# Inverse transform folded: cosine and sine sums over half of the positions, joined by ACT and VectorE

## The chip, the cores and the metric

One Trainium2 chip. The program runs on all 8 cores, each with its own 4 of the 32 samples and no exchange between cores. The metric is the device time of the slowest core. A core has TensorE (PE, matmuls into 8 banks of PSUM), VectorE (DVE), ScalarE (ACT), GpSimd (POOL, which cannot reach PSUM) and SyncE (SP, which issues DMAs here). Each engine works off its own list in order; semaphores tie the lists together.

## The reference

```python
def rpe_net(idx, ...): ...                        # positional network, gives the lag filter a
u = silu(x @ Wu.T + bu);  v = silu(x @ Wv.T + bv)
y = rfft(v, 2n, axis=2) * rfft(a, 2n, axis=1)     # convolution over the sequence by frequency
out = irfft(y, 2n, axis=2)[:, :, :n, :]
attn = u * out @ Wo.T + bo
...
hidden = relu(einsum('td,edf->etf', xf, W1) + b1) # all 8 experts, then weighted by top-2 gates
eout = einsum('etf,efd->etd', hidden, W2) + b2
```

Around it: a token mixing convolution (128 taps, depthwise) first, h = h + attn(layernorm(h)), then h = h + experts(layernorm(h)). Everything is float32. A sample has n = 248 positions left, 128 features and 384 channels of u and v.

## The kernel before, in words

A core holds 4 samples in 2 groups (t) of 2; a group is 496 tokens, and the tokens of a sample are laid in two halves of 124, the second in reverse order. The Fourier transforms are matmuls against tables. For precision most products are done in three matmuls of a high and a low part: high by high, high by low, low by high, each operand split into a part that the array takes exactly and the rest. ACT mostly makes the high part by a copy, and DVE, POOL or an accumulating DMA makes the low part by a subtraction.

The forward transform of a sample b (`forward(b)`) leaves cosine sums (m = 0, 1) and sine sums (m = 2, 3) of 124 frequencies each. DVE multiplies them by the filter's spectrum (`products`, `sums`) into yc and ys; ACT copies their high parts (`y_high`), and the low parts y_lo come from DVE (`first_low`) for the cosines of samples 0 and 1 and from POOL (`low_y`) for the rest. The inverse (`inverse(b, k, c)`, lines 625 to 641) takes y as the weights: for k = 0 the cosines, for k = 1 the sines, and for each of 3 chunks c of 128 channels it adds 6 matmuls of 248 columns of the table `inv_hl` into bank 4 + c, half b % 2. So a sample has 36 of them and all four 144. When both samples of a group are in, DVE multiplies each bank by u (`gated`, L1303) into y_sb, and PE projects y_sb by wo (`prep_att`, L651), in fp32, two records a chunk. The steps after it (bias and residual, centring, variance, normalising, gate, top-2, `prep_h2` to `prep_turn`) prepare the group for the experts.

PE's list is written out by hand. Around the first group it is: forward(1), inverse(0), forward(2), inverse(1), prep_att(0), forward(3), prep_xc(0), inverse(2) with prep_var(0) and prep_rb(0) in it, the k = 0 half of inverse(3), and then the expert loop: 64 steps (t, k), each an up matmul group (L772 to L776, 3 of 496 columns) and, 4 steps later, a down group (L794, L795, L816). In the loop's steps 3 to 5 stand the remaining three pieces of inverse(3), and in step 14 prep_att(1). In each step ACT makes hid and hid_hi and DVE hid_lo; a hid buffer is free after three steps.

Between these, ACT splits the expert weights (w1_high, w2_high), and DVE and POOL have their shares; the second half of w2 is split by POOL inside the loop, where POOL also adds each expert's scaled output. The inverse table is loaded by two DMAs from POOL's queue once the lag spectrum is done.

Of the kernel before, what the change touches and what calls it, by code (L numbers as in the profile page):

```python
# [50 lines left out]
def build(nc, x, start, lagw, uv, uv_first, wo, rows, w1, w2, lag_dft, fwd_parts, inv_parts, out):  # L51
    comb_dram = nc.dram_tensor("comb_dram", [T, NE * GROUPS, HALF], F32).ap()

    with ExitStack() as ctx:
        def sem(name):
            return ctx.enter_context(nc.semaphore(name))
# [29 lines left out]
        lag_table = in_sbuf(raw)("lag_table", [HALF, LF, 2 * FREQ])  # L86
        t_fold = in_sbuf(raw)("t_fold", [HALF, 2, LF, P])
        raw.close()
        inv_hl = sb("inv_hl", [HALF, MF, 2 * LO], F32R)
        yc, ys = sb("yc", [HALF, 2, CH]), sb("ys", [HALF, 2, CH])  # L90
        PR = 4
        pr = [sb(f"pr{r}", [HALF, 2, CH]) for r in range(PR - 1)]
# [55 lines left out]
        def second_weights(half):  # L148
# [95 lines left out]
        top_steps, route_steps, comb_done, combT, cT_done = (  # L244
            sem(n) for n in ("top_steps", "route_steps", "comb_done", "combT", "cT_done"))
        comb_stored = sem("comb_stored")
        CB_PARTS = 4
        CE = NE // CB_PARTS
        cb_in = [sem(f"cb_in{h}") for h in range(CB_PARTS)]
# [21 lines left out]
        def half_of(h):  # L271

            return slice(LO * h, LO * h + LO)

        def last_down(h):

# [60 lines left out]
        def _(pool):  # L337
# [83 lines left out]

            pool.wait_ge(g_mm, 2)
            for rows_of in (slice(0, EVEN_ROWS), slice(EVEN_ROWS, HALF)):
                pool.dma_start(inv_hl[rows_of], inv_parts[rows_of]).then_inc(inv_in, 16)
            pool.wait_ge(rows_in, 16)
            pool.wait_ge(spec_done, 1)
            pool.tensor_tensor(spec[0:1, 0], spec[0:1, 0], row_sb[0:1, R_BR:R_BR + CH], ALU.add).then_inc(spec_bias, 1)
# [13 lines left out]
            low_y(2, 1)  # L441
            low_w2(0)
            low_w1(3)
            low_y(3, 0)
            low_w2(1)
            low_y(3, 1)

            def add(t, e):
                pool.wait_ge(scaled_done, NE * t + e + 1)
# [11 lines left out]
        def _(pe):  # L461
# [159 lines left out]
            def inverse(b, k, c):  # L621

                t, half = b // NB, b % NB
                if b == 0 and k == 0:

                    if c == 0:
                        pe.wait_ge(inv_in, 32)
                    pe.wait_ge(u_act, U_BEFORE[c])
                if c == 0:
                    pe.wait_ge(ylo_done, 2 * b + k + 1)  # L630
                if t > 0 and half == 0 and k == 0:
                    pe.wait_ge(y_done, MC * (t - 1) + c + 1)
                o = bank[4 + c][:, LO * half:LO * half + LO]
                for m in (2 * k, 2 * k + 1):
                    hi, lo = (inv_hl[:, m, LO * p:LO * p + LO] for p in range(2))
                    yh, yl = y_hi[b % 2][:, m, P * c:P * c + P], y_lo[b % 2][:, m, P * c:P * c + P]
                    pe.matmul(o, yh, hi, start=m == 0, stop=False, skip_group_check=True)  # L637
                    pe.matmul(o, yh, lo, start=False, stop=False, skip_group_check=True)  # L638
                    mm = pe.matmul(o, yl, hi, start=False, stop=m == MF - 1, skip_group_check=True)  # L639
                if k == 1:  # L640
                    mm.then_inc(inv_mm, 1)

# [207 lines left out]
        def _(act):  # L850
# [140 lines left out]
            def prep_sq(t):  # L991
# [3 lines left out]
                act.activation(sq2[:], AT[:, 0:TOK], ACT.Square).then_inc(sq2_done, 1)  # L995
                act.activation(xc2[:], AT[:, 0:TOK], ACT.Copy).then_inc(xc2_done, 1)

            def prep_rstd(t):

                act.wait_ge(var2, t + 1)  # L1000
                act.activation(rs_l[:], AT[0:HALF, 0:GROUPS], ACT.Ln, bias=eps_col[0:HALF]).then_inc(rs2_log, 1)
                act.wait_ge(rs2_log, t + 1)
                act.activation(rs_y[:], rs_l[:], ACT.Exp, scale=-0.5).then_inc(rs2_exp, 1)
# [9 lines left out]
            def w2_high(e):  # L1013
                if e == 0:
                    act.wait_ge(w2_in[0], 16)
                act.activation(w2_hi[0][:, e], w2_raw[0][:, e], ACT.Copy)
                act.activation(w2_lo[0][:, e], w2_raw[0][:, e], ACT.Copy, scale=-1.0).then_inc(w2_neg_done, 1)
# [16 lines left out]
            w1_high(5)  # L1034
            eo_high(3)
            w2_high(0)
            w1_high(6)
            w2_high(1)
            y_high(2, 0)
# [4 lines left out]
            y_high(3, 0)  # L1044
            w2_high(2)
            prep_hi(0)
            w2_high(3)
            y_high(3, 1)

            def hidden(j):  # L1050

# [12 lines left out]
            for t in range(T):  # L1064
                for k in range(NE * FC):
                    if t == 0:
                        if k == 2:
                            prep_exp(0)
                        if k == 20:
                            prep_sq(1)  # L1070
                        if k == 23:
                            prep_rstd(1)
                        if k == 28:
                            prep_hi(1)
                    elif k == 0:
                        prep_exp(1)

                    j = NE * FC * t + k
                    hidden(j)
                    if j > 0:  # L1080
                        hidden_hi(j - 1)
# [3 lines left out]
        def _(dve):  # L1085
# [210 lines left out]
                dve.tensor_tensor(y_lo[b][:, 0:2], yc[:], y_hi[b][:, 0:2].bitcast(F32), ALU.subtract  # L1296
                                  ).then_inc(ylo_done, 1)

            def gated(t, c):
                dve.wait_ge(inv_mm, MC * (NB * t + NB - 1) + c + 1)  # L1300
                if t > 0:
                    dve.wait_ge(att_done, t)
                dve.tensor_tensor(y_sb[:, c], bank[4 + c][:, 0:TOK], u[t][:, c], ALU.mult).then_inc(y_done, 1)  # L1303

            def prep_h2(t):
                dve.wait_ge(att_done, t + 1)
# [95 lines left out]
            first_low(1)  # L1402
            products(2)
            for c in range(MC):
                gated(0, c)
            sums(2)
            prep_h2(0)
            products(3)
# [1 line left out]
            prep_rstd(0)  # L1410
            product_sum(3, 1)
            prep_xn(0)
            prep_lo(0)

            def scale(t, e):
                dve.wait_ge(down_mm, NE * FC * t + FC * e + FC)
# [6 lines left out]
            for t in range(T):  # L1423
                for k in range(NE * FC):
                    if t == 0:
# [4 lines left out]
                            prep_comb(0)  # L1430
                        if k == 2:
                            prep_turn(0)
                        if 9 <= k < 9 + MC:
                            gated(1, k - 9)
                        if k == 15:
                            prep_h2(1)
                        if k == 22:
# [115 lines left out]
```

## Time and profile before

| | us |
|---|---|
| median of 3 timed runs | 167.98 (167.22 to 168.93) |
| profiled execution | 167.61 |
| its span, slowest core (0) | 165.8 |
| spans of the other cores | 164.5 to 165.0 |
| PE busy | 160.1 (97%), 814 matmuls |
| weight loads (PEld) busy | 132.5 (80%) |
| DVE / ACT / POOL busy | 128.0 / 127.2 / 73.9 |
| inverse matmuls L637, L638, L639 | 48 each, mean 302, 278, 277 ns |

How to read it: matmuls overlap one another, so the mean of one (302 ns) is not its cost; the step from the start of one to the start of the next is. An engine's busy share says little where the engines wait for each other in turn; what counts is who ends a wait of PE.

### The profile page before, as it was taken

Reading aid. Unit: us, or ns where it says so; the run is one execution under the profiler, and the core shown is the slowest. Engines: PE = TensorE matmul, PEld = TensorE weight load, DVE = VectorE, ACT = ScalarE, POOL = GpSimd, SP = SyncE. Lnnn points to the kernel's source line nnn. Section 1 sums busy time; section 2 is a strip of 40 time slices with the busy share of each in tenths; the row PEclk is TensorE's granted clock in tenths of the full one; section 3 lists DMA queues with packets and bytes.
Section 4 is the critical chain, followed back from the end, with each engine's and each line's share of the span. In section 5 each row is a group of like instructions: output and inputs, shape, how many; then the busy total and the mean of one; then the engine's idle time right before and its main releaser. Section 6 shows DMA issues by size and latency. Waiting matters only on the chain.

```text
span 165.8 us, 2580 instructions; the slowest of 8 cores (164.5 to 165.8 us)
## 1 busy us (share of the span) xinstructions
PE 160.1 (97%) x814; PEld 132.5 (80%) x814; DVE 128.0 (77%) x261; ACT 127.2 (77%) x232; POOL 73.9 (45%) x71
## 2 busy tenths in 40 slices
PE   7899999999999999899999999999999999999991
PEld 7446798999997898688877878788888888888890
DVE  6887888696999997764794956989886776596763
ACT  3565768999997764868874878697988888899960
POOL 7589502263566872600288275343034321434142
PEclk9999999999999999999999999999999999999999
DMA  5946759999053599743830000000004830000001
GB/s 74 236 162 142 168 105 298 286 250 241 0 93 48 112 236 196 127 83 67 291 138 0 0 2 0 0 0 4 0 4 78 326 149 4 2 0 0 0 0 61
DMA packets 5603, 16.52 MB, mean 100 GB/s; under 512 B 1119, under 2 KB 2017, under 8 KB 5334
## 3 DMA queue, kind: packets, MB, share of 16 engines
q1 hardware_dynamic: 4096, 11.14, 23.7%
q0 software_dynamic: 1488, 5.21, 16.4%
q8 instruction: 6, 0.10, 0.2%
q14 instruction: 7, 0.06, 0.1%
q10 hardware_dynamic: 6, 0.01, 0.0%
HBM read 15.23 MB, written 0.54 MB: 95 GB/s over the span
## 4 chain that ended last, share of the span: by engine, by line
PE 89%; DVE 4%; POOL 2%; DMA 1%; issue 1%; ACT 1%; DVEq 0%
PE ps L795 9%; PE ps L794 9%; PE ps L772 8%; PE ps L776 8%; PE ps L773 8%; PE ps L816 8%; PE ps L651 3%; PE ps L464 3%; PE ps L466 3%; PE ps L465 3%; PE ps L637 3%; PE ps L488 2%; PE ps L638 2%; PE ps L639 2%; PE ps L494 2%; DVE ys L1280 2%
## 5 line engine op out<-in xcount | busy, mean ns | idle before, releaser
L1454 DVE TENSOR_TENSOR hid_lo<-hid,hid_hi 128x496 fp32r<-128x496 f32 x64 | 49.6, 777 | 21.7 <-ACT hid_hi L1062 21.3
L1056 ACT ACTIVATE hid<-ps,start_sb 128x496 f32<-128x496 f32 x64 | 43.1, 674 | 14.8 <-PE ps L776 12.2
L452 POOL TENSOR_TENSOR h<-h,scaled 128x496 f32<-128x496 f32 x15 | 25.1, 1677 | 58.5 <-DVE scaled L1420 58.5
L1062 ACT ACTIVATE hid_hi<-hid 128x496 fp32r<-128x496 f32 x64 | 39.1, 611 | 0.5
L772 PE MATMUL ps<-hl,w_hi 128*128 128x496 f32 x64 | 26.2, 410 | 0.0
L794 PE MATMUL ps<-hid_hi,w_hi 128*128 128x496 f32 (+1 forms) x68 | 25.5, 375 | 0.0
L795 PE MATMUL ps<-hid_hi,w_lo 128*128 128x496 f32 (+1 forms) x68 | 25.4, 374 | 0.0
L776 PE MATMUL ps<-hl,w_hi 128*128 128x496 f32 x64 | 24.9, 390 | 0.0
L773 PE MATMUL ps<-hl,w_lo 128*128 128x496 f32 x64 | 24.7, 387 | 0.0
L816 PE MATMUL ps<-hid_lo,w_hi 128*128 128x496 f32 x60 | 23.2, 386 | 0.0
L637 PE MATMUL ps<-inv_hl,y_hi 124*128 124x248 f32 x48 | 14.5, 302 | 0.6 <-POOL y_lo L418 0.6
L794 PEld LDWEIGHTS ps<-hid_hi,w_hi 128*128 128x128 f32 x68 | 12.8, 188 | 2.3
L795 PEld LDWEIGHTS ps<-hid_hi,w_lo 128*128 128x128 f32 x68 | 12.8, 188 | 2.3
L772 PEld LDWEIGHTS ps<-hl,w_hi 128*128 128x128 f32 x64 | 12.0, 188 | 2.8 <-issue 0.5
L776 PEld LDWEIGHTS ps<-hl,w_hi 128*128 128x128 f32 x64 | 12.0, 188 | 2.7 <-DVE hl L1330 0.4
L773 PEld LDWEIGHTS ps<-hl,w_lo 128*128 128x128 f32 x64 | 12.1, 188 | 2.6 <-issue 0.7
L638 PE MATMUL ps<-inv_hl,y_hi 124*128 124x248 f32 x48 | 13.3, 278 | 0.0
L639 PE MATMUL ps<-inv_hl,y_lo 124*128 124x248 f32 x48 | 13.3, 277 | 0.0
L816 PEld LDWEIGHTS ps<-hid_lo,w_hi 128*128 128x128 f32 x60 | 11.3, 188 | 2.2
L1420 DVE SCALAR_TENSOR_TENSOR scaled<-ps,start_sb,cb 128x496 f32<-128x496 f32 x15 | 10.9, 728 | 1.2 <-DMA cb<-comb_dram 1.2
L637 PEld LDWEIGHTS ps<-inv_hl,y_hi 124*128 124x128 f32 x48 | 9.0, 188 | 1.9 <-POOL y_lo L418 1.3
L418 POOL TENSOR_TENSOR y_lo<-ys,y_hi 124x768 fp32r<-124x768 f32 x4 | 7.6, 1912 | 5.4 <-ACT y_hi L989 4.3
(207 smaller groups left out, 326.9 us busy)
## 6 DMA issues: line engine op xcount, KB each, us to landing
cb<-comb_dram SPq DMA_DIRECT2D x8, 496.0 KB, 7.7
w_lo<-w POOLq DMA_DIRECT2D x6, 512.0 KB, 6.8
w_raw<-w SPq DMA_DIRECT2D x4, 512.0 KB, 7.7
w_raw<-w SPq DMA_DIRECT2D x2, 1024.0 KB, 7.7
inv_hl<-inv_parts POOLq DMA_DIRECT2D x1, 868.0 KB, 9.6
xt<-x_t SPq DMA_DIRECT2D x2, 375.0 KB, 6.6
lag_table<-lag_dft SPq DMA_DIRECT2D x1, 480.5 KB
fwd_hl<-fwd_parts POOLq DMA_DIRECT2D x1, 480.5 KB, 4.9
```

What stands on the lines that cost most here:

```text
L452: pool.tensor_tensor(h2[t][:], h2[t][:], scaled[e % 2][:], ALU.add).then_inc(added, 1)
L637: pe.matmul(o, yh, hi, start=m == 0, stop=False, skip_group_check=True)
L638: pe.matmul(o, yh, lo, start=False, stop=False, skip_group_check=True)
L772: pe.matmul(o, w1_hi[:, e, w], hl3[t][:, 0], start=True, stop=False)
L773: pe.matmul(o, w1_lo[:, e, w], hl3[t][:, 0], start=False, stop=False)
L776: pe.matmul(o, w1_hi[:, e, w], hl3[t][:, 1], start=False, stop=True).then_inc(up_mm, 1)
L794: pe.matmul(o, w_hi, a, start=f == 0, stop=False)
L795: pe.matmul(o, w_lo, a, start=False, stop=False)
L816: pe.matmul(DOWN[e % 2][:, 0:TOK], w_hi, hid_lo[k % NR][:], start=False, stop=f == FC - 1).then_inc(down_mm, 1)
L1056: act.activation(hid[j % NH][:], bank[k % 2][:, 0:TOK], ACT.Relu, bias=col(C_B1 + k)).then_inc(hid_r, 1)
L1062: act.activation(hid_hi[j % NR][:], hid[j % NH][:], ACT.Copy).then_inc(hid_h, 1)
L1454: dve.tensor_tensor(hid_lo[k % NR][:], hid[j % NH][:], hid_hi[k % NR][:].bitcast(F32), ALU.subtract).then_inc(hid_l, 1)
```

## The change

The positions of a sample lie symmetrically around its centre, so for position l and its mirror the cosine sums are equal and the sine sums are opposite. The changed kernel computes both sums for one half of the positions only: the three products of the cosines go to the first 124 columns of the sample's place in the bank, those of the sines to the second 124. FOLDED = (0, 1) turns it on for both groups. Only the first 124 columns of each row of the table are used, and the load brings only those. The number of matmuls and their weights stay; the moving side has 124 columns instead of 248.

The halves are then joined. For each bank ACT copies the sine sums of the two samples once as they are and once negated (`odd_halves`, two operations of 2 x 124 elements) into the buffer xc2 or sq2, in turn; DVE adds the cosine sums, read twice from PSUM, into y_sb (`join`), and then multiplies by u in place (`gated_join`). For group 0, ACT's three pairs stand after w2_high(0), and DVE's operations where `gated` stood. For group 1, ACT's pairs stand in steps 5, 6 and 8 of the expert loop, the joins one step later and the multiplies two steps later, where before `gated` stood in steps 9 to 11.

Apart from that, the two low parts of sample 3 move from POOL to DVE, and ACT's y_high(3, 1) now stands ahead of w2_high(3).

```diff
--- before.py
+++ after.py
@@ -86,7 +86,8 @@
         lag_table = in_sbuf(raw)("lag_table", [HALF, LF, 2 * FREQ])
         t_fold = in_sbuf(raw)("t_fold", [HALF, 2, LF, P])
         raw.close()
-        inv_hl = sb("inv_hl", [HALF, MF, 2 * LO], F32R)
+        INV = HALF
+        inv_hl = sb("inv_hl", [HALF, MF, 2 * INV], F32R)
         yc, ys = sb("yc", [HALF, 2, CH]), sb("ys", [HALF, 2, CH])
         PR = 4
         pr = [sb(f"pr{r}", [HALF, 2, CH]) for r in range(PR - 1)]
@@ -244,6 +245,7 @@
         top_steps, route_steps, comb_done, combT, cT_done = (
             sem(n) for n in ("top_steps", "route_steps", "comb_done", "combT", "cT_done"))
         comb_stored = sem("comb_stored")
+        odd_out, joined = sem("odd_out"), sem("joined")
         CB_PARTS = 4
         CE = NE // CB_PARTS
         cb_in = [sem(f"cb_in{h}") for h in range(CB_PARTS)]
@@ -271,6 +273,22 @@
         def half_of(h):
             return slice(LO * h, LO * h + LO)
+        FOLDED = (0, 1)
+        ODD_AT = (5, 6, 8)
+        def fold_of(t):
+            return MC * FOLDED.index(t)
+        def odd_signed(n):
+            return (xc2, sq2)[n % 2][:].rearrange("p (b s l) -> p b s l", b=NB, s=2)
+        def halves_of(c):
+            return bank[4 + c][:, 0:TOK].rearrange("p (b s l) -> p b s l", b=NB, s=2)
         def last_down(h):
@@ -421,7 +439,9 @@
             pool.wait_ge(g_mm, 2)
             for rows_of in (slice(0, EVEN_ROWS), slice(EVEN_ROWS, HALF)):
-                pool.dma_start(inv_hl[rows_of], inv_parts[rows_of]).then_inc(inv_in, 16)
+                pool.dma_start(inv_hl[rows_of].rearrange("p m (k l) -> p (m k) l", k=2),
+                               inv_parts[rows_of].rearrange("p m (k l) -> p (m k) l", k=2)[:, :, 0:HALF]
+                               ).then_inc(inv_in, 16)
             pool.wait_ge(rows_in, 16)
             pool.wait_ge(spec_done, 1)
             pool.tensor_tensor(spec[0:1, 0], spec[0:1, 0], row_sb[0:1, R_BR:R_BR + CH], ALU.add).then_inc(spec_bias, 1)
@@ -441,9 +461,7 @@
             low_y(2, 1)
             low_w2(0)
             low_w1(3)
-            low_y(3, 0)
             low_w2(1)
-            low_y(3, 1)
             def add(t, e):
                 pool.wait_ge(scaled_done, NE * t + e + 1)
@@ -630,13 +648,18 @@
                     pe.wait_ge(ylo_done, 2 * b + k + 1)
                 if t > 0 and half == 0 and k == 0:
                     pe.wait_ge(y_done, MC * (t - 1) + c + 1)
-                o = bank[4 + c][:, LO * half:LO * half + LO]
+                folded = t in FOLDED
+                width = HALF if folded else LO
+                at = LO * half + (HALF * k if folded else 0)
+                o = bank[4 + c][:, at:at + width]
                 for m in (2 * k, 2 * k + 1):
-                    hi, lo = (inv_hl[:, m, LO * p:LO * p + LO] for p in range(2))
+                    hi, lo = (inv_hl[:, m, INV * p:INV * p + width] for p in range(2))
                     yh, yl = y_hi[b % 2][:, m, P * c:P * c + P], y_lo[b % 2][:, m, P * c:P * c + P]
-                    pe.matmul(o, yh, hi, start=m == 0, stop=False, skip_group_check=True)
+                    begins = m == 0 or folded and m == 2
+                    ends = m == MF - 1 or folded and m == 1
+                    pe.matmul(o, yh, hi, start=begins, stop=False, skip_group_check=True)
                     pe.matmul(o, yh, lo, start=False, stop=False, skip_group_check=True)
-                    mm = pe.matmul(o, yl, hi, start=False, stop=m == MF - 1, skip_group_check=True)
+                    mm = pe.matmul(o, yl, hi, start=False, stop=ends, skip_group_check=True)
                 if k == 1:
                     mm.then_inc(inv_mm, 1)
@@ -995,6 +1018,18 @@
                 act.activation(sq2[:], AT[:, 0:TOK], ACT.Square).then_inc(sq2_done, 1)
                 act.activation(xc2[:], AT[:, 0:TOK], ACT.Copy).then_inc(xc2_done, 1)
+            def odd_halves(t, c):
+                n = fold_of(t) + c
+                act.wait_ge(inv_mm, MC * (NB * t + NB - 1) + c + 1)
+                if n >= 2:
+                    act.wait_ge(joined, n - 1)
+                if n % 2 == 1 and t == 1 or n == 1:
+                    act.wait_ge(lo2, t)
+                odd = halves_of(c)[:, :, 1]
+                act.activation(odd_signed(n)[:, :, 0], odd, ACT.Copy)
+                act.activation(odd_signed(n)[:, :, 1], odd, ACT.Copy, scale=-1.0).then_inc(odd_out, 1)
             def prep_rstd(t):
                 act.wait_ge(var2, t + 1)
@@ -1034,6 +1069,8 @@
             w1_high(5)
             eo_high(3)
             w2_high(0)
+            for c in range(MC):
+                odd_halves(0, c)
             w1_high(6)
             w2_high(1)
             y_high(2, 0)
@@ -1044,8 +1081,8 @@
             y_high(3, 0)
             w2_high(2)
             prep_hi(0)
+            y_high(3, 1)
             w2_high(3)
-            y_high(3, 1)
             def hidden(j):
@@ -1066,6 +1103,8 @@
                     if t == 0:
                         if k == 2:
                             prep_exp(0)
+                        if k in ODD_AT:
+                            odd_halves(1, ODD_AT.index(k))
                         if k == 20:
                             prep_sq(1)
                         if k == 23:
@@ -1296,11 +1335,29 @@
                 dve.tensor_tensor(y_lo[b][:, 0:2], yc[:], y_hi[b][:, 0:2].bitcast(F32), ALU.subtract
                                   ).then_inc(ylo_done, 1)
-            def gated(t, c):
-                dve.wait_ge(inv_mm, MC * (NB * t + NB - 1) + c + 1)
+            def join(t, c):
+                n = fold_of(t) + c
+                dve.wait_ge(odd_out, n + 1)
                 if t > 0:
                     dve.wait_ge(att_done, t)
-                dve.tensor_tensor(y_sb[:, c], bank[4 + c][:, 0:TOK], u[t][:, c], ALU.mult).then_inc(y_done, 1)
+                even = halves_of(c)[:, :, 0].unsqueeze(2).to_broadcast([P, NB, 2, HALF])
+                dve.tensor_tensor(y_sb[:, c].rearrange("p (b s l) -> p b s l", b=NB, s=2), even, odd_signed(n),
+                                  ALU.add).then_inc(joined, 1)
+            def gated_join(t, c):
+                dve.wait_ge(joined, fold_of(t) + c + 1)
+                dve.tensor_tensor(y_sb[:, c], y_sb[:, c], u[t][:, c], ALU.mult).then_inc(y_done, 1)
+            def low_y(b, k):
+                if k == 0:
+                    dve.wait_ge(inv_mm, MC * (b - 2) + MC)
+                    dve.wait_ge(ylo_done, 2 * b)
+                dve.wait_ge(yhi_done, 2 * b + k + 1)
+                dve.tensor_tensor(y_lo[b % 2][:, 2 * k:2 * k + 2], (yc, ys)[k][:],
+                                  y_hi[b % 2][:, 2 * k:2 * k + 2].bitcast(F32), ALU.subtract).then_inc(ylo_done, 1)
             def prep_h2(t):
                 dve.wait_ge(att_done, t + 1)
@@ -1402,7 +1459,10 @@
             first_low(1)
             products(2)
             for c in range(MC):
-                gated(0, c)
+                join(0, c)
+                if c > 0:
+                    gated_join(0, c - 1)
+            gated_join(0, MC - 1)
             sums(2)
             prep_h2(0)
             products(3)
@@ -1410,7 +1470,9 @@
             prep_rstd(0)
             product_sum(3, 1)
             prep_xn(0)
+            low_y(3, 0)
             prep_lo(0)
+            low_y(3, 1)
             def scale(t, e):
                 dve.wait_ge(down_mm, NE * FC * t + FC * e + FC)
@@ -1430,8 +1492,10 @@
                             prep_comb(0)
                         if k == 2:
                             prep_turn(0)
-                        if 9 <= k < 9 + MC:
-                            gated(1, k - 9)
+                        if k - 1 in ODD_AT:
+                            join(1, ODD_AT.index(k - 1))
+                        if k - 2 in ODD_AT:
+                            gated_join(1, ODD_AT.index(k - 2))
                         if k == 15:
                             prep_h2(1)
                         if k == 22:
```

ACT, from the split of w2's first block on, around the end of inverse(1). Before (w are the expert weights):

```order
L1016 ACTIVATE w_hi<-w_raw 128x512 [waits w2_in0]
L1017 ACTIVATE w_lo<-w_raw 128x512
L873 ACTIVATE w_hi<-w_raw 128x512 [waits w1_in3]
L874 ACTIVATE w_lo<-w_raw 128x512
L1016 ACTIVATE w_hi<-w_raw 128x512
L1017 ACTIVATE w_lo<-w_raw 128x512
L989 ACTIVATE y_hi<-yc 124x768 [waits yc_done,inv_mm]
L873 ACTIVATE w_hi<-w_raw 128x512 [waits w1_in3]
L874 ACTIVATE w_lo<-w_raw 128x512
L989 ACTIVATE y_hi<-ys 124x768 [waits ys_done,inv_mm]
```

And now (xc and sq are the two buffers of the negated and plain sine sums):

```order
L1051 ACTIVATE w_hi<-w_raw 128x512 [waits w2_in0]
L1052 ACTIVATE w_lo<-w_raw 128x512
L1030 ACTIVATE xc<-ps 128x2x124 [waits inv_mm]
L1031 ACTIVATE xc<-ps 128x2x124
L1030 ACTIVATE sq<-ps 128x2x124 [waits lo2,inv_mm]
L1031 ACTIVATE sq<-ps 128x2x124
L1030 ACTIVATE xc<-ps 128x2x124 [waits joined,inv_mm]
L1031 ACTIVATE xc<-ps 128x2x124
L896 ACTIVATE w_hi<-w_raw 128x512 [waits w1_in3]
L897 ACTIVATE w_lo<-w_raw 128x512
L1051 ACTIVATE w_hi<-w_raw 128x512
L1052 ACTIVATE w_lo<-w_raw 128x512
```

Six copies have come in behind the first block of w2; the waits are for inverse(1) (inv_mm) and, for the third pair, for the first join.

DVE, after the products of sample 2, before:

```order
L1270 TENSOR_TENSOR pr<-ps,spec 124x768 [waits ys_done]
L1303 TENSOR_TENSOR y_sb<-ps,u 128x496 [waits inv_mm] x3
L1280 TENSOR_TENSOR yc<-pr 124x768 [waits odd_used,even_used,ylo_done]
L1280 TENSOR_TENSOR ys<-pr 124x768 [waits odd_used,even_used,ylo_done]
L1307 SCALAR_TENSOR_TENSOR h<-ps,start_sb,ht 128x496 [waits att_done]
L1265 TENSOR_TENSOR pr<-ps,spec 124x768 [waits yc_done,fwd_mm]
```

And now (L1345 is the join, L1351 the multiplication by u):

```order
L1309 TENSOR_TENSOR pr<-ps,spec 124x768 [waits ys_done]
L1345 TENSOR_TENSOR y_sb<-ps,xc 128x496 [waits odd_out]
L1345 TENSOR_TENSOR y_sb<-ps,sq 128x496 [waits odd_out]
L1351 TENSOR_TENSOR y_sb<-y_sb,u 128x496 [waits joined]
L1345 TENSOR_TENSOR y_sb<-ps,xc 128x496 [waits odd_out]
L1351 TENSOR_TENSOR y_sb<-y_sb,u 128x496 [waits joined] x2
L1319 TENSOR_TENSOR yc<-pr 124x768 [waits odd_used,even_used,ylo_done]
L1319 TENSOR_TENSOR ys<-pr 124x768 [waits odd_used,even_used,ylo_done]
L1364 SCALAR_TENSOR_TENSOR h<-ps,start_sb,ht 128x496 [waits att_done]
L1304 TENSOR_TENSOR pr<-ps,spec 124x768 [waits yc_done,fwd_mm]
```

Three operations have become six, each behind another engine or behind the one before.

DVE, from the sum of sample 3 to the gate's result, before:

```order
L1168 TENSOR_TENSOR spread<-ident,rs_y 124x496 [waits rs2_steps]
L1280 TENSOR_TENSOR ys<-pr 124x768 [waits odd_used,even_used,ylo_done]
L1326 TENSOR_TENSOR sq<-ps,xc 128x496 [waits xc2_done,rb2]
L1330 TENSOR_TENSOR hl<-sq,hl 128x496 [waits hi2]
L1337 TENSOR_TENSOR lg<-ps,start_sb 124x32 [waits gate_mm]
```

And now:

```order
L1207 TENSOR_TENSOR spread<-ident,rs_y 124x496 [waits rs2_steps]
L1319 TENSOR_TENSOR ys<-pr 124x768 [waits odd_used,even_used,ylo_done]
L1383 TENSOR_TENSOR sq<-ps,xc 128x496 [waits xc2_done,rb2]
L1359 TENSOR_TENSOR y_lo<-yc,y_hi 124x768 [waits yhi_done,ylo_done,inv_mm]
L1387 TENSOR_TENSOR hl<-sq,hl 128x496 [waits hi2]
L1359 TENSOR_TENSOR y_lo<-ys,y_hi 124x768 [waits yhi_done]
L1394 TENSOR_TENSOR lg<-ps,start_sb 124x32 [waits gate_mm]
```

The two low parts stand on both sides of the tokens' low part (hl), the first behind the normalising (sq), which waits for PE's broadcast (rb2).

## Rows read from the trace of the kernel before

**Rows 1.** the profile page: span, busy time and instructions of an engine, granted clock

```profile
span 165.8 us, 2580 instructions; the slowest of 8 cores (164.5 to 165.8 us)
PE 160.1 (97%) x814; PEld 132.5 (80%) x814; DVE 128.0 (77%) x261; ACT 127.2 (77%) x232; POOL 73.9 (45%) x71
...
PEclk9999999999999999999999999999999999999999
```

**Rows 2.** timeline of PE, first inverse: start us, duration us, engine, line, operation, form, count

```profile
41.22 0.28 PE L637 MATMUL ps<-inv_hl,y_hi 124*128 124x248 f32 x1
...
45.35 0.33 PE L464 MATMUL ps<-eo_hi,fwd_hl 124*124 124x384 f32 x1
```

**Rows 3.** timeline of PE, gate of the first group: weights of 124 columns, moving 8

```profile
66.36 0.25 PE L681 MATMUL ps<-gate_hl,hl 128*124 128x8 f32 x1
...
67.01 0.25 PE L681 MATMUL ps<-gate_hl,hl 128*124 128x8 f32 x1
```

**Rows 4.** groups by line and form: count, busy us, mean ns, idle before

```profile
L949 ACT ACTIVATE g_hi<-ps 128x248 fp32r<-128x248 f32 x2 | 0.8, 388 | 0.0
...
L1303 DVE TENSOR_TENSOR y_sb<-ps,u 128x496 f32<-128x496 f32 x6 | 3.8, 666 | 0.0
...
L1296 DVE TENSOR_TENSOR y_lo<-yc,y_hi 124x768 fp32r<-124x768 f32 x2 | 1.9, 956 | 0.0
```

**Rows 5.** timeline of PE around the first output projection

```profile
47.52 0.38 PE L637 MATMUL ps<-inv_hl,y_hi 124*128 124x248 f32 x1
...
51.75 2.66 PE L651 MATMUL ps<-y_sb,wo_sb 128*128 128x496 f32 x6
...
54.43 0.34 PE L465 MATMUL ps<-eo_lo,fwd_hl 124*124 124x384 f32 x1
```

**Rows 6.** timeline of ACT and DVE, same stretch

```profile
50.00 0.62 ACT L1017 ACTIVATE w_lo<-w_raw 128x512 fp32r<-128x512 f32 x1
...
50.84 1.83 DVE L1303 TENSOR_TENSOR y_sb<-ps,u 128x496 f32<-128x496 f32 x3
```

**Rows 7.** timeline of PE, POOL and DVE from 61 us to 69.4 us

```profile
61.61 1.04 PE L668 MATMUL ps<-spread,ones 124*128 124x496 f32 x2
63.24 0.38 PE L637 MATMUL ps<-inv_hl,y_hi 124*128 124x248 f32 x1
65.42 0.39 PE L772 MATMUL ps<-hl,w_hi 128*128 128x496 f32 x1
69.37 0.38 PE L637 MATMUL ps<-inv_hl,y_hi 124*128 124x248 f32 x1 [0.64 <-POOL y_lo L418]
...
61.01 2.17 POOL L418 TENSOR_TENSOR y_lo<-yc,y_hi 124x768 fp32r<-124x768 f32 x1 [1.03 <-ACT y_hi L989]
...
61.42 2.59 DVE L1280 TENSOR_TENSOR ys<-pr 124x768 f32<-124x768 f32 x1
63.93 0.66 DVE L1326 TENSOR_TENSOR sq<-ps,xc 128x496 f32<-128x496 f32 x1
```

**Rows 8.** timeline of DVE, POOL and PE in the expert loop, 81 us to 86 us

```profile
81.01 0.73 DVE L1420 SCALAR_TENSOR_TENSOR scaled<-ps,start_sb,cb 128x496 f32<-128x496 f32 x1 [0.56 <-DMA cb<-comb_dram]
...
82.83 1.17 DVE L1454 TENSOR_TENSOR hid_lo<-hid,hid_hi 128x496 fp32r<-128x496 f32 x1
...
81.83 1.64 POOL L452 TENSOR_TENSOR h<-h,scaled 128x496 f32<-128x496 f32 x1 [12.51 <-DVE scaled L1420]
...
84.55 1.76 POOL L404 TENSOR_TENSOR w_lo<-w_raw,w_hi 128x512 fp32r<-128x512 f32 x1
...
84.37 0.39 PE L772 MATMUL ps<-hl,w_hi 128*128 128x496 f32 x1
```

**Rows 9.** timeline of POOL, and DMA issues with us to landing, of the inverse table

```profile
26.33 1.13 POOL L424 DMA_DIRECT2D inv_hl<-inv_parts  x2 [7.48 <-PE ps L560]
...
inv_hl<-inv_parts POOLq DMA_DIRECT2D x1, 868.0 KB, 9.6
```

**Rows 10.** timeline of DVE: end of the routing of group 0

```profile
71.11 0.22 DVE L1371 TENSOR_TENSOR comb<-oh 124x32 f32<-124x32 f32 x1
```

## Prediction

> **What bounds the kernel now.** I read the page first: its busy line and the line of the granted clock. TensorE (PE) works 160.1 of 165.8 us, at full clock in all 40 slices [rows 1]; the reader should see that an edit is worth what it takes off PE's row of work, or what gap it opens there. Then the timeline of PE through the inverse transforms: is the pace of these matmuls set by their columns or by something else? Then ACT, DVE and POOL at the places where PE takes something from them. The profiled execution took 167.61 us (span 165.8), 0.37 under the median of the three timed runs, 167.98; the sum is made against 167.61.
>
> **What the fold takes from PE.** There are 144 inverse matmuls before and after; only their moving side shrinks, from 248 to 124 columns, and each still loads its own 128 columns of weights (y). The first sample's 36 take from 41.22 to 45.35, so 0.1147 us each [rows 2]. What would a short one cost? The nearest rows are the gate matmuls: 124 columns of weights, 16 or 8 moving. From the first of these rows to the last there are six steps in 0.65 us, 0.108 each [rows 3], though hardly anything is streamed. So the weight load sets that pace, and for 128 weight columns I scale it by 128/124 to 0.111 us. The fold then saves 0.0035 x 144 = 0.5 us in all. The other end is a cost in step with columns, half of 0.1147, or 0.057 each; that is rival A. I take 0.111, because those gate rows have the same type and nearly the same weights. Some of the 0.5 us is given where PE waits anyway, so I count -0.4.
>
> The Trainium skill, page "TensorE: Matmul & The Clock Gate", section "Back-to-back issue gap", gives about 81 ns for each load-and-matmul pair at 128 columns in a sustained stream; by that the 144 would save up to 4.9 us of PE's time, and the gate rows of this trace, at 108 ns, speak against it.
>
> **The first output projection (+1.8).** Before, DVE multiplied the three finished banks by u in one operation each, 50.84 to 52.67 [rows 6], 0.61 apart, and hid nearly all of it: PE ran its six projection records from 51.75 and was back in step at 54.43, the second forward matmul [rows 5], so the next stage started in effect at 54.25. Now each bank goes ACT (two copies of 248 elements), DVE join, DVE multiply, and PE stands in order behind it. ACT is free at 50.62 [rows 6] while the first bank is ready by about 50.5. A copy of 248 elements from PSUM has a mean of 0.39 us [rows 4]; two, partly overlapped, I set at 0.7. The first pair ends at 51.3 and the second at 52.0. The third may not start before the first join has read its buffer, and ends at 52.7. DVE's join and multiply have the size of the old multiply, 0.67 each [rows 4] and about 0.6 in a row: join 51.3 to 52.0, join to 52.6, multiply to 53.2, join to 53.8, multiply to 54.4, multiply to 55.0. PE needs 0.83 us per chunk (six records in 2.5). It starts at 53.2, waits for the second chunk to 54.4, and ends at 54.4 + 1.66 = 56.1. That is 1.8 to 1.9 later than 54.25; I take +1.8. Bounds: +1.5 (a copy pair of 0.55) and +2.1 (0.8, and a slow handover at each of seven hops). Behind the late multiply on DVE stand the sums of sample 2; behind them ACT's high parts and POOL's low parts, which have to be there when PE reaches sample 2. Moved by the same 1.8 they come just in time, as before. Behind the copies on ACT stand two weight splits that nobody waits for soon.
>
> **Low parts of sample 3 (+1.0, then -0.8).** Before, POOL worked on the first of them from 61.01 to 63.18, and DVE's sum, two operands in SBUF, took 2.59 us beside it [rows 7] where the same size takes 0.96 [rows 4]: it was held up until POOL finished. That goes, so DVE no longer loses 1.6 us. But in the new order DVE makes the low part after the normalised tokens, which wait for PE's broadcast. That broadcast stood at 61.61 [rows 7] and moves to about 63.3. The tokens follow at 64.4 to 65.05, and the low part, 0.96 [rows 4], ends at 66.0. PE is done with the matmuls before at about 65.0. So sample 3 waits 1.0 us (bounds 0.6 and 1.3). The gain comes at the second half: before, PE stood idle 0.64 until 69.37 for POOL's second low part [rows 7], and with the restart and a short wait for the low part of the tokens that is 0.8. Now DVE has it at about 67.4, and PE asks at 70.9; -0.8.
>
> **Routing (+0.1).** DVE finishes the routing of group 0 at 71.33 [rows 10], 4.1 us after the gate matmuls end; PE turned it at 72.2. With the idle gap gone, PE reaches the turn about 4.1 us after the gate: 0.1 of wait.
>
> **The expert loop (+0.6).** For the second group three joins and six short copies come into steps 5 to 10. ACT has some 0.15 us of slack a step and 1.3 us until PE needs its output; three pairs fit. DVE is tighter, because the multiply now has both operands in SBUF, as has the low part of hidden. Such an operation is held up while POOL works: the one at 82.83 took 1.17, ending 0.53 after POOL's addition, which runs from 81.83 to 83.47 [rows 8]. Scaling of the first expert waits for its DMA (81.01 [rows 8]), so with everything 1.5 later it is at 82.7. Then come the multiply to 84.0 and the low part of step 8, which is held to about 85.1 and ends at 85.7. Before, it ran right behind the scaling. ACT's step 11 waits for it, ends at 86.4, and PE's step 13, which stood at 84.37 [rows 8] and is now due at 85.9, waits 0.5. With a little for the rest, +0.6; bounds 0 and 2.1.
>
> **At nothing.** The table: halved bytes, but in runs of 496 bytes. It was issued from 26.33 and landed 9.6 us later [rows 9], near 37; PE wants it at 41.22 [rows 2], so 3.6 us cover it even after the second part. POOL loses two operations and nobody waits for what is behind them. ACT's last two high parts swap places, before a wait for PE.
>
> **Sum.** 167.61 - 0.4 + 1.8 + 1.0 - 0.8 + 0.1 + 0.6 = 169.9 us.
>
> **Rivals.** A, which ends as not slower: the weight load does not set the pace, and 124 columns cost 0.06 us. The first two samples give nothing, as their gain ends at the new chain (ACT is not free before 50.62). The two halves of sample 3 are 0.9 shorter each, of which the wait for the routing takes back about 0.6: 169.9 - 1.2 = 168.7, which is no measurable change. It decides below about 0.085 us a matmul. For it: PE's records do overlap. Against it: [rows 3]. 0.15.
> B: DVE becomes the pace of steps 9 to 11. If the low part of step 9 does not get in before POOL's second operation (the like of the one from 84.55, 1.76 long [rows 8]), it ends near 88.5 and PE's third down matmul waits one to one and a half more: 171.2. Before, DVE got in by under 0.1 us, so this is a matter of chance. 0.2.
> C: the short runs make the table late. If landing took twice as long, 21 us from 27, PE would wait from 41.2 to 48: 175. Against it: half the bytes, while two loads of weights ran beside it. 0.05.
> D: the chain is hidden better than my hand schedule has it, and only the gains remain (-0.4 and -0.8): 166.4 at best, 0.06.
> My forecast 0.54; its own range is 168.7 to 170.8.
>
> **Numbers.** 1% of 167.98 is 1.7 us, about what timing can tell from no change. Slower by over 1% (above 169.7) holds B, C and two thirds of the forecast: 0.61. Within 1%: the rest of the forecast, A and some of D, 0.32. Faster 0.07. The range 168.0 to 171.6 leaves out C, most of D and the tail of B.
>
> **What would show it.** Right: inverse matmuls 0.11 apart; PE's projection stretched from 2.5 to over 4 us, with idle time ended by the multiply; an idle gap of about 1 us ahead of sample 3 ended by DVE's low part; none of the 0.64 later; DVE's sum back at 0.95. Wrong: a pace of 0.09 or less (A), a gap of PE beyond step 12 of over 1 us (B), PE waiting for the table (C), or no gap at the projection (D).

## The result, and the profile after

The changed kernel took 179.57 us (median of 4 runs, 178.73 to 181.82) against 167.60 for the kernel before beside it: ratio 1.072, interval 1.059 to 1.085. The forecast was 169.9, and its range ended at 171.6. The profiled execution took 178.73 us, 11.1 more than before's 167.61. Some executions of any kernel are disturbed on the cores of one die and take longer: ratios here and below leave them out, medians are over all, and the loss stands in the undisturbed executions of the change too.

The page of the changed kernel, to be set against [rows 1]; its last row is the group of one of the three inverse matmuls (busy us, mean ns, idle before):

```profile
span 176.9 us, 2603 instructions; the slowest of 8 cores (167.3 to 176.9 us)
...
PE 169.0 (96%) x814; PEld 139.4 (79%) x814; DVE 133.3 (75%) x269; ACT 129.6 (73%) x244; POOL 69.7 (39%) x69
...
PEclk9999999999996965555999999999999999999998
...
L660 PE MATMUL ps<-inv_hl,y_hi 124*128 124x124 f32 x48 | 16.0, 332 | 0.5 <-DVE y_lo L1359 0.5
```

The same 814 matmuls keep PE busy 8.9 us longer, with half the columns in 144 of them, and the clock line is no longer all nines: one low slice, and then a run of fives. 0.50 is the lower of the two levels of TensorE's clock, 1.2 instead of 2.4 GHz. The view of the cores shows that this is not the same everywhere:

```profile
core: us from the first to the last instruction, mean granted TensorE clock
...
core 2: 176.9 us, clock 0.930
...
core 5: 169.6 us, clock 0.980
core 6: 167.3 us, clock 1.000
```

Span goes with clock. Core 6, with the same program, has a span 9.6 us shorter than core 2. At a mean of 0.930 core 2 spent 2 x 0.070 x 176.9 = 24.8 us at half clock; if all of that were work of PE in step with its clock it would have cost 12.4. So the clock can account for all 9.6 us between the two cores, and on core 6 the change can be read without it. Before, the spans were 164.5 to 165.8 at 0.996 to 1.000.

Core 2 of the changed kernel by stretches (length, PE busy and matmuls, granted clock, share of DMA, GB/s):

```profile
48.00:52.00 4.00, 2.56 (x24) 1.00 0.41 71
52.00:56.00 4.00, 4.00 (x7) 0.64 0.68 124
56.00:60.00 4.00, 4.00 (x21) 0.94 0.00 0
60.00:64.00 4.00, 4.00 (x34) 0.92 0.71 158
64.00:68.00 4.00, 3.54 (x12) 0.50 0.95 222
68.00:72.00 4.00, 4.00 (x19) 0.50 0.94 170
72.00:76.00 4.00, 4.00 (x15) 0.50 0.61 110
76.00:80.00 4.00, 4.00 (x16) 0.50 0.01 2
80.00:84.00 4.00, 4.00 (x16) 0.52 0.02 4
```

There are two falls. The first comes about 1 us after PE's idle time at the first projection, inside the projection, and lasts about 3 us. The second is the expensive one, some 20 us. It begins in the inverse of sample 2, in a stretch in which PE was never idle, as its timeline shows (start, duration):

```profile
63.18 0.27 PE L661 MATMUL ps<-inv_hl,y_hi 124*128 124x124 f32 x1
63.29 0.38 PE L662 MATMUL ps<-inv_hl,y_lo 124*128 124x124 f32 x1
63.47 0.42 PE L660 MATMUL ps<-inv_hl,y_hi 124*128 124x124 f32 x1
63.68 0.42 PE L661 MATMUL ps<-inv_hl,y_hi 124*128 124x124 f32 x1
```

The step between two short matmuls goes from 0.11 to 0.21 in the middle of the row, and from 52.0 to 63.3 PE was busy 11.29 of 11.30 us (the first fall lies in this time too). The wait for sample 3's low part comes only after it, so that wait cannot have caused it. The clock then stays down through the busy expert steps, until about 83.8.

**Core 6, the change at full clock.** Its waits of PE, the longest of each kind:

```profile
PE ps L674 <- DVE y_sb L1351: 1.4, 1, 1.4
...
PE ps L660 <- DVE y_lo L1359: 1.0, 1, 1.0
PE ps L660 <- DMA inv_hl<-inv_parts: 0.6, 1, 0.6
PE ps L795 <- ACT hid L1093: 0.3, 1, 0.3
```

And from its timelines of PE, ACT and DVE, in the order of the forecast's steps:

```profile
40.82 0.33 PE L660 MATMUL ps<-inv_hl,y_hi 124*128 124x124 f32 x1 [0.61 <-DMA inv_hl<-inv_parts]
...
41.21 0.27 PE L660 MATMUL ps<-inv_hl,y_hi 124*128 124x124 f32 x1
...
44.78 0.27 PE L662 MATMUL ps<-inv_hl,y_lo 124*128 124x124 f32 x1
...
52.62 3.01 PE L674 MATMUL ps<-y_sb,wo_sb 128*128 128x496 f32 x6 [1.45 <-DVE y_sb L1351]
...
55.64 0.34 PE L483 MATMUL ps<-eo_lo,fwd_hl 124*124 124x384 f32 x1
...
65.49 0.33 PE L660 MATMUL ps<-inv_hl,y_hi 124*128 124x124 f32 x1 [1.02 <-DVE y_lo L1359]
```

```profile
50.54 0.68 DVE L1345 TENSOR_TENSOR y_sb<-ps,xc 128x496 f32<-128x496 f32 x1 [0.78 <-ACT xc L1031]
...
52.97 1.25 DVE L1351 TENSOR_TENSOR y_sb<-y_sb,u 128x496 f32<-128x496 f32 x2
...
62.62 0.95 DVE L1319 TENSOR_TENSOR ys<-pr 124x768 f32<-124x768 f32 x1
...
83.46 1.75 DVE L1518 TENSOR_TENSOR hid_lo<-hid,hid_hi 128x496 fp32r<-128x496 f32 x1
```

From 41.21 to 44.78 there are 32 steps: 0.1116 us each, the forecast's 0.111. The chain of copies, joins and multiplies, the gap ahead of sample 3 and the long low part of hidden in the loop are all there.

### The profile page after: what moved, and what is told of

Its sections match the earlier page's. It is cut to its first block, busy times and chain, and to the rows that moved or that the text cites. A ratio compares the mean times of both kernels' runs of the same rounds, so it can differ in the third digit from the quotient of the medians.

```text
span 176.9 us, 2603 instructions; the slowest of 8 cores (167.3 to 176.9 us)
## 1 busy us (share of the span) xinstructions
PE 169.0 (96%) x814; PEld 139.4 (79%) x814; DVE 133.3 (75%) x269; ACT 129.6 (73%) x244; POOL 69.7 (39%) x69
## 4 chain that ended last, share of the span: by engine, by line
PE 82%; DVE 6%; ACT 5%; issue 2%; DMA 1%; DVEq 0%; ACTq 0%
PE ps L795 8%; PE ps L796 8%; PE ps L799 8%; PE ps L817 7%; PE ps L818 7%; PE ps L839 7%; PE ps L674 4%; PE ps L662 3%; PE ps L660 3%; PE ps L661 3%; PE ps L482 2%; PE ps L484 2%; PE ps L483 2%; PE ps L691 2%; DMA start_sb<-start 1%
## 5 line engine op out<-in xcount | busy, mean ns | idle before, releaser
L1518 DVE TENSOR_TENSOR hid_lo<-hid,hid_hi 128x496 fp32r<-128x496 f32 x64 | 50.4, 795 | 20.3 <-ACT hid_hi L1099 19.9
L795 PE MATMUL ps<-hl,w_hi 128*128 128x496 f32 x64 | 27.9, 436 | 0.3 <-ACT hid L1093 0.3
L796 PE MATMUL ps<-hl,w_lo 128*128 128x496 f32 x64 | 25.9, 405 | 0.0
L799 PE MATMUL ps<-hl,w_hi 128*128 128x496 f32 x64 | 25.8, 403 | 0.0
L660 PE MATMUL ps<-inv_hl,y_hi 124*128 124x124 f32 x48 | 16.0, 332 | 0.5 <-DVE y_lo L1359 0.5
L795 PEld LDWEIGHTS ps<-hl,w_hi 128*128 128x128 f32 x64 | 12.8, 199 | 3.3 <-ACT hid L1093 1.0
L661 PE MATMUL ps<-inv_hl,y_hi 124*128 124x124 f32 x48 | 15.1, 315 | 0.0
L662 PE MATMUL ps<-inv_hl,y_lo 124*128 124x124 f32 x48 | 15.1, 315 | 0.0
L796 PEld LDWEIGHTS ps<-hl,w_lo 128*128 128x128 f32 x64 | 12.8, 199 | 2.6 <-issue 0.7
L799 PEld LDWEIGHTS ps<-hl,w_hi 128*128 128x128 f32 x64 | 12.7, 199 | 2.6
L839 PEld LDWEIGHTS ps<-hid_lo,w_hi 128*128 128x128 f32 x60 | 11.4, 190 | 2.3
L660 PEld LDWEIGHTS ps<-inv_hl,y_hi 124*128 124x128 f32 x48 | 11.1, 232 | 2.0 <-issue 0.7
L661 PEld LDWEIGHTS ps<-inv_hl,y_hi 124*128 124x128 f32 x48 | 11.1, 232 | 1.0 <-issue 0.7
```

The costliest lines, as they stand in the source:

```text
L660: pe.matmul(o, yh, hi, start=begins, stop=False, skip_group_check=True)
L795: pe.matmul(o, w1_hi[:, e, w], hl3[t][:, 0], start=True, stop=False)
L796: pe.matmul(o, w1_lo[:, e, w], hl3[t][:, 0], start=False, stop=False)
L799: pe.matmul(o, w1_hi[:, e, w], hl3[t][:, 1], start=False, stop=True).then_inc(up_mm, 1)
L839: pe.matmul(DOWN[e % 2][:, 0:TOK], w_hi, hid_lo[k % NR][:], start=False, stop=f == FC - 1).then_inc(down_mm, 1)
L1518: dve.tensor_tensor(hid_lo[k % NR][:], hid[j % NH][:], hid_hi[k % NR][:].bitcast(F32), ALU.subtract).then_inc(hid_l, 1)
```

## The experiments

The first round asked: is the loss the work of joining, or the short matmuls, or the moved low parts? In the first kernel the inverse matmuls keep 248 columns and the whole table, and all copies, joins, multiplies and moved low parts are as in the change; it adds halves that are not the sums of half a table, so only its time counts.

```diff
-        INV = HALF
+        INV = LO
-                folded = t in FOLDED
+                folded = False
```

> The inverse matmuls keep their 248 columns and the whole table is loaded; everything else of the change stays: ACT's copies, joins, multiplications, low parts on DVE. It leaves the reference's values (the joined halves are not sums of cosines and sines). Theory G (the idle gap of about 1.5 us ahead of the first projection lowers the clock): granted clock 0.93 to 0.99 on most cores as in the changed kernel, and about 180 us. Theory C (the short matmuls lower it, the gap only adds): clock 1.00 on all cores and 169.5 us, that is the change's chain alone with inverse matmuls of 0.115 us. Theory GC (both are needed): the same 169.5.

Measured: 170.27 us against 168.13 (ratio 1.013, interval 1.009 to 1.017). The clock was at least 0.995 on every core of all ten executions, although PE had the same gaps as in the change:

```profile
PE ps L672 <- DVE y_sb L1349: 1.4, 1, 1.4
...
PE ps L658 <- DVE y_lo L1357: 1.0, 1, 1.0
```

So the join and its waits cost 2.1 us (the moved low parts add nothing to that, as the fourth run shows), and beside wide matmuls they leave the clock alone.

The second is the counterpart: 124 columns and half of the table, but DVE multiplies the bank as it is by u, without copies and joins (the halves are not joined, so the sums are left unfinished).

```diff
-            for c in range(MC):
-                odd_halves(0, c)
...
             for c in range(MC):
-                join(0, c)
-                if c > 0:
-                    gated_join(0, c - 1)
-            gated_join(0, MC - 1)
+                gated(0, c)
```

> The inverse matmuls have 124 columns and the half table, but DVE multiplies the banks by u directly as before, with no copies and no join; the low parts of sample 3 are on DVE. It leaves out the joining of the halves. PE then has no gap ahead of the projection. Theory C: clock under 1 on most cores, 173 us or more. Theories G and GC: clock 1.00 and 167.0 to 167.6 us (0.5 less on PE, the early wait of sample 3 against the later one).

Measured: 177.22 us, ratio 1.036 (1.023 to 1.048), six executions from 173.42 to 195.29 us; the two above 190 are not in the ratio. The gap of 1.4 us is gone, and the clock still falls. Core 6 of the profiled execution falls twice, the first time inside the inverse of sample 0:

```profile
42.70 0.27 PE L662 MATMUL ps<-inv_hl,y_lo 124*128 124x124 f32 x1
42.81 0.32 PE L660 MATMUL ps<-inv_hl,y_hi 124*128 124x124 f32 x1
42.93 0.42 PE L661 MATMUL ps<-inv_hl,y_hi 124*128 124x124 f32 x1
43.15 0.42 PE L662 MATMUL ps<-inv_hl,y_lo 124*128 124x124 f32 x1
...
46.35 0.42 PE L662 MATMUL ps<-inv_hl,y_lo 124*128 124x124 f32 x1
```

From 42.93 to 46.35 there are 16 steps of 0.214 us, against 0.111 ahead of them. The last idle time before was 0.80 us, 2 us earlier, for the table. The clock was back at 49.7. Ahead of the second fall, at 63.4, PE was busy 13.40 of 13.40 us, all of it at full clock (length, PE busy and matmuls, clock, DMA share, GB/s):

```profile
50.00:63.40 13.40, 13.40 (x92) 1.00 0.47 109
```

So neither the join nor idle time of PE is needed for the long fall.

The Trainium skill, page "TensorE: Matmul & The Clock Gate", section "HAM oscillation — how this bites in real kernels", puts such losses on the waits for DMA between short groups of matmuls. The fall at 63.4 does not agree: nothing was waited for in the 13.40 us ahead of it, and the measurement decides.

The third has the fold alone, with sample 3's low parts back on POOL:

```diff
+            low_y(3, 0)
             low_w2(1)
+            low_y(3, 1)
```

> The fold and join as in the change, but the low parts of sample 3 on POOL and ACT's order as before. If the second, long fall of the clock comes from the wait ahead of sample 3 for DVE's low part, this kernel keeps only the first fall: clock above 0.98 and about 172 us. If it comes from the short matmuls of samples 2 and 3 whoever makes the low parts, it stays at about 180 us.

Measured: 177.33 us, ratio 1.053 (1.042 to 1.065). The falls are the same: 22 of 32 cores in four executions had a mean clock under 0.985. So the moved low parts are not needed for the falls; whether they have a share in the 2.2 us by which the median of the change is higher is open.

The fourth has the low parts alone, no fold:

> Only the second part of the change: low parts of sample 3 on DVE, ACT's swapped order; no fold, whole table, direct multiplication. By my sum: +1.0 for the wait of the first half, which without the 1.8 shift and with matmuls of 0.115 us stays, and -0.8 for the second: 167.6 to 168.0, clock 1.00, no measurable change. Rival: the freed sum on DVE (2.6 to 0.95 us) lets everything behind it start earlier: 166.8. Rival by the clock: a gap of about 1 us is enough to lower it, then 170 or more.

Measured: 168.05 us against 168.13, ratio 1.000 (0.995 to 1.004). PE waits 0.9 us for the first low part and no longer for the second: the two cancel.

The second round asked what makes the clock fall. Are PE's gaps needed? The fifth is the change with dense work put into the places of the two gaps: products of a tile of ones, in fp32, into banks that are free.

```diff
+                    pe.matmul(bank[at][:, 0:P], ones[:], ones[:], start=True, stop=True)
...
             inverse_all(1)
+            fill(6, 7)
             prep_att(0)
...
+            pe.wait_ge(even_used, 2 * B)
+            fill(4, 0)
```

> The changed kernel with idle time of PE filled: six calls of an fp32 matmul of 128 columns into the bank of the projection ahead of it, and four ahead of sample 3, with a wait for the products of sample 3. If the gaps are needed for the clock to fall, it stays at 1.00 and the time is 170 to 171. Theory C (the short matmuls alone do it, as the run without the join showed by a fall in the middle of an unbroken row of them): the first fall gets rarer, since PE has wide work between, the second stays; clock 0.94 to 0.97, 175 to 178 us.

Measured: 177.02 us in four executions against 167.51, without an interval. On its profiled execution the first fall is gone on all cores, and the second is left on two of eight:

```profile
core 4: 166.9 us, clock 0.998
core 5: 169.4 us, clock 0.980
core 6: 175.7 us, clock 0.939
core 7: 167.0 us, clock 0.998
```

Over four executions 12 of 32 cores were under 0.985, against 31 of 48 for the change. But the time is that of the slowest core, and in each execution at least one fell. Whether the filling helps because it closes the gaps or because it is dense work itself, this run doesn't tell. It shows that no idle time is needed for the second fall: core 6 was busy 3.94 and 4.00 of 4 us in all stretches from 48 to 64.

The sixth folds group 0 alone, the seventh group 1 alone, both with the whole table:

```diff
-        FOLDED = (0, 1)
+        FOLDED = (0,)
```

> Fold and join for the first group alone (72 short matmuls, samples 0 and 1), 248 columns and the whole table for the second; low parts on DVE. Theory C: only the first fall, some 3 to 5 us long, which costs about 2 us where it comes; with the chain of the first projection (+1.8) and little in the expert loop 171 to 172.5 us, clock 0.98 to 1.00. If instead the first fall sets off the long second one, 177 or more.

> Fold and join for the second group alone (samples 2 and 3), the first as before; low parts on DVE. No gap ahead of the first projection. Theory C: the long fall from about 61 to 80 us on most cores, clock 0.94 to 0.96, 175 to 178 us. If the gap ahead of the projection or the first fall were needed, clock 1.00 and 168 to 168.5.

Measured: group 0 alone 171.20 us, ratio 1.020 (1.013 to 1.027); group 1 alone 175.23 us, ratio 1.044 (1.036 to 1.052). Core 2 of each by stretches, first with group 0 folded:

```profile
52.00:56.00 4.00, 4.00 (x7) 0.64 0.61 115
56.00:60.00 4.00, 4.00 (x22) 0.94 0.15 27
60.00:64.00 4.00, 4.00 (x35) 1.00 0.95 258
```

Then with group 1 folded:

```profile
52.00:56.00 4.00, 4.00 (x21) 1.00 0.70 127
56.00:60.00 4.00, 4.00 (x35) 0.93 0.84 258
60.00:64.00 4.00, 3.54 (x12) 0.50 0.97 177
```

Each fall belongs to its own group. Group 0 gives the short one at 52 to 57 us, which needs the gap at the projection as well: with the gap filled, and with short matmuls but no gap, no core of the profiled executions fell there. (The early fall of the second kernel on core 6, too, came in group 0, behind the wait for the table.) Group 1 gives the long one. Since the table is whole in both, the half table is not its cause.

The eighth keeps everything of the second but the width and the half table: 186 columns in each inverse matmul, the whole table, no join (its sums mean nothing).

```diff
-                width = HALF if folded else LO
+                width = 3 * HALF // 2
```

> Dose: all inverse matmuls with 186 columns, between the 124 of the change and the 248 of before, the whole table loaded, no copies and no join, low parts on DVE; the sums are of no use. Pace: the weight load still sets it, 0.111 us each. Clock: with 124 columns it fell on all profiled cores, with 248 on none. If the fall goes by how much of the time PE streams columns, 186 (0.7 of the time against 0.5) lies between: falls on fewer cores or none, 167.5 to 172 us. If it goes by the short form as such, as with 124: 177.

Measured: 168.27 us, ratio 1.001 (0.992 to 1.009), no core under 0.99 in four executions. Its pace is that of the short ones, nine steps in 1.01 us, 0.112 each:

```profile
41.93 0.27 PE L658 MATMUL ps<-inv_hl,y_hi 124*128 124x186 f32 x1
...
42.94 0.27 PE L658 MATMUL ps<-inv_hl,y_hi 124*128 124x186 f32 x1
```

So two kernels issue the same number of weights and matmuls at the same pace, one with 186 and one with 124 moving columns; the first keeps the clock and the second loses it; the half table, the other difference between them, was ruled out by the sixth and seventh.

The ninth is the attempt to beat both. No fold; sample 3's low parts on DVE, the first ahead of the normalised tokens instead of behind them:

```diff
+            low_y(3, 0)
             prep_xn(0)
             prep_lo(0)
+            low_y(3, 1)
```

> No fold. Both low parts of sample 3 are on DVE, as in the kernel that had only that, but the first one now stands ahead of the normalised tokens (prep_xn) instead of behind them, so it no longer waits for PE's broadcast. Kernel with the low parts alone: 168.05 us against 168.13 before, with PE waiting 0.9 us for the first low part; the 0.64 us wait for the second one was gone. My theory, that these two waits cancelled: the 0.9 us wait goes or shrinks to under 0.3, the normalised tokens are about 1 us later, nobody waits for them soon, and the time is 0.5 to 1.0 us under before (ratio 0.994 to 0.997). Rival: the tokens' low part is late in its place, PE waits for it ahead of the gate or in the first steps of the expert loop, and the time is equal to before within 0.2 us. The granted clock stays at 1.00 in both, since all inverse matmuls have 248 columns.

Measured: 166.79 us (12 runs) against 167.57 (17 runs), ratio 0.996 (0.993 to 0.999). All waits of PE that the view lists for its slowest core are early ones, none for a low part:

```profile
PE ps L487 <- DVE busy L1119: 1.0, 1, 1.0
PE ps L532 <- DVE n_scale L1167: 1.0, 1, 1.0
PE ps L504 <- DVE n_sq L1134: 0.4, 1, 0.4
```

It is a small gain, 0.4% with an interval that ends just under 1, but it is faster than both kernels.

**All cores of all executions.** Each run lists span and clock of each core. Taken together, they separate the price of the clock from that of the instructions:

| kernel | cores x executions | median span of those at 0.995 or more (how many) | under 0.985 |
|---|---|---|---|
| before | 8 x 43 | 164.9 (340) | 0 |
| the change | 8 x 6 | 166.7 (7) | 31 |
| wide, joined | 8 x 10 | 167.4 (80) | 0 |
| narrow, not joined | 8 x 6 | 164.1 (2) | 46 |
| fold, low parts on POOL | 8 x 4 | 166.7 (4) | 22 |
| low parts alone | 8 x 10 | 165.0 (79) | 0 |
| change and filling | 8 x 4 | 166.6 (17) | 12 |
| group 0 folded | 8 x 4 | 166.6 (8) | 3 |
| group 1 folded | 8 x 6 | 165.3 (5) | 43 |
| 186 columns | 8 x 4 | 165.1 (31) | 0 |
| low part early | 8 x 12 | 164.1 (94) | 0 |

A short fall alone leaves a core at about 0.99, so it doesn't show in the last column: with group 0 folded 21 of 32 cores lie between 0.985 and 0.995. Of the 48 cores of the change, 7 ran it at full clock, and their median is 1.8 us above before's. The 31 under 0.985 have a median of 175.0. With so many falling, the slowest core of an execution always did.

## Why the prediction was wrong

**The step that failed** stands in the paragraph on what bounds the kernel: PE "at full clock in all 40 slices". That was read as a property of the machine, and every duration in the sum is one of full clock. It was a property of the kernel before, whose inverse matmuls had 248 columns. The fold keeps the pace (0.115 to 0.111) and halves what each matmul streams. That is the very argument with which the forecast gave the fold a gain of only 0.4, and it had a second side that was not drawn: at the same pace, half the streaming is half the work of the array while the row lasts. That the width decides is what the kernels with 124, 186 and 248 columns show; how the chip comes from fewer columns to a lower clock they don't show. No rival had it, and the range of 3.6 us was made of instruction costs alone. It cost 9.6 us (176.9 against 167.3) of the 11.1 by which the slowest span grew.

**The rest of the sum**, at full clock, by medians of the table:

- The first projection and the expert loop, forecast +1.8 and +0.6: the wide, joined kernel is 2.4 above the one with the low parts alone. On core 6 PE had finished inverse(1) at 51.0 and was in step at 55.64, 4.64 us later; before, the same core took 2.67, from 50.33 to 53.00. So +2.0, within its bounds. The wait of PE ahead of it was 1.45 us. In the loop PE waited 0.27 us for ACT, behind the low part that was held for 1.75 us from 83.46, where the forecast had it held to 85.1. The place was right, the size (0.5 there) too large.
- Low parts, forecast +1.0 - 0.8 + 0.1: measured 0.1. The wait was 1.02 us, the 0.64 of POOL was gone, and DVE's sum took 0.95 instead of 2.59 us [rows 7].
- The inverse matmuls, forecast -0.4: -0.7 from the wide to the narrow kernel with joins, -0.9 without (from 7 and 2 cores, so rough). Pace as forecast: 0.1116 at 124 columns, beside 0.112 at 186 and 0.115 at 248. Rival A falls. The Trainium skill, page "TensorE: Matmul & The Clock Gate", section "Back-to-back issue gap", has about 81 ns for a load and matmul at 128 columns; these 124-column ones, at 111 ns, do not agree, and the measurement decides.
- The table, set at nothing with "3.6 us cover it": wrong. On core 6 its two parts landed 14.5 and 14.7 us after issue, where the same core before had 11.4 and 12.8, and PE waited 0.61 us until 40.82. This is rival C's mechanism at a small size. The landing differs from core to core, 5.5 to 14.5 us for the larger part in this one execution, and 7.7 to 11.6 before; only core 6 waited. The landing in [rows 9] is that of one core, and no bound was put around it.

These sum to +1.8 where the forecast had +2.3: the profiled core 6, with the 1.8 us around the span, would have given 169.1. That would have been inside the range, in part by luck: the inverse matmuls gave about 0.3 more than forecast, and the wait for the table cost 0.61 that no term held. Rivals B and D did not occur: no gap past step 12 over 1 us, and the gap at the projection is there.

What stays open: why a given core falls and its neighbour doesn't (in the profiled execution of the change core 7 fell once, core 5 late and briefly, core 6 not at all), and how much of the filling's effect is closed gaps. The runs show only how often it happens.

## What to carry to other kernels

When an edit halves the columns of a matmul whose pace is set by its weights, it may save almost nothing, as here (0.111 against 0.115 us), and cost the clock of what stands behind it: put a rival "clock falls" with the price of the following stretch at half speed (here 20 us of it) beside the sum. Read the clock of every core, not of one, in such a kernel: the slowest core sets the time, and a core that kept its clock shows what the edit costs by itself. Where two moves cancel, as the low parts did, look at which of the two waits can be had without the other.

## What the hardware showed beyond that

TensorE's clock went to its lower level while PE had no idle time: at 63.4 on core 6 of the kernel without the join, after 13.40 us busy at full clock. It stayed there for 3 to 20 us (both on core 2 of the change), though PE was busy at least 3.54 of every 4 us. The steps of 124-column matmuls then took 0.214 instead of 0.111 us, although a weight load sets their pace: so the load slows with the clock too. The same program on the same chip lost between nothing and 9.6 us by core.
